# Feed-forward operands of a transformer layer: summed and halved as rows, turned by DMA transposes

## The chip, the cores and the metric

The kernel runs on one core of a Trainium2 chip. The metric is the time of one execution in microseconds on the device; the median of three runs before the change is 1714.22 us (1712.44 to 1714.35). TensorE (PE) multiplies and turns, VectorE (DVE), ScalarE (ACT) and GpSimd (POOL) work element by element, SyncE (SP) issues the DMAs.

## The reference

One layer over 32 batches of 128 rows of 512 numbers in float32: self-attention, cross-attention, feed-forward, each with a layer norm ahead and a residual behind. What the change touches is the last part:

```python
ln_out = layernorm(x, ln3_s, ln3_b)
mlp_out = gelu(ln_out @ w1 + b1) @ w2 + b2      # w1: 512 x 2048, w2: 2048 x 512
return x + mlp_out
```

## The kernel before

Each float32 operand of a product is kept as two float16 parts, HI and LO (the rounded value and what is left of it), and a product is three passes (LO x HI, HI x LO, HI x HI) that add up in PSUM.

The feed-forward part (`mlp`) runs over NM = 8 groups of MB = 4 batches, so 512 rows at a time. Group 0 multiplies plainly, 16 columns-of-128 of w1 (`up`) with the matching rows of w2 (`down`), while the weights are still loaded and split (`first`). Groups 1 to 7 (`steady`, six of them in a loop of two, the last by itself) form their up products with seven half-size products instead of eight: the input, transposed, is cut into four blocks b11, b12, b21, b22 (by half of the features and half of the rows), and the seven operands of a group are B11, B21, B22 and the sums T1 to T4. A group has eight pairs (`up_pair(g, p)`): seven products into bank_a, bank_b (m_ps_x) and bank_c, bank_d (m_ps_h), 42 matmuls, and beside them two `down` of the pair before, 24 matmuls into m_ps_y. VectorE puts the seven products together (`gather`), ScalarE does the gelu and the HI part (`gelu`, `high`), VectorE the LO part (`low`).

The operands of group g + 1 are made while group g runs. VectorE normalizes the four batches in pairs 1 to 4 (`norm`, into xn, rows as they lie: 128 rows on the partitions). TensorE turns each batch with four 128 x 128 transposes (`flip`, L1577) into PSUM: batches 0 and 1 between the two `down` of pair 4, batches 2 and 3 in pair 5. ScalarE copies them into xf (`copy_flip`, L1645). GpSimd makes the four sums t_f from xf (`make_t`, L1858 to L1863). At the end of pair 6 ScalarE casts all seven operands into the HI half of xo (`x_high`, L1656), and VectorE subtracts that from the float32 value into the LO half (`x_low`, L1733). There are two xo, for odd and even groups. The first product of pair 0 of group g + 1 waits for all fourteen.

In group 0 the same steps for group 1 lie between the weights: the flips at k = 7 to 10, `make_t` at k = 11, the operands at k = 13 and 14. GpSimd also makes the sums of weights there (`make_s`).

Every engine runs its instructions in the written order and waits on semaphores; SP's queue holds the loads of rows (`load_x`, `load_res`), the stores and, in group 0, the weights.

Of the kernel before, what the change touches and what calls it, by code (L numbers as in the profile page):

```python
# [8 lines left out]
F32 = mybir.dt.float32  # L9
F32R = mybir.dt.float32r  # L10
F16 = mybir.dt.float16
# [50 lines left out]
def xattn_layer(nc, a, out):  # L62
# [22 lines left out]
    with ExitStack() as top:  # L85
# [150 lines left out]
        def attention(st):  # L236
# [178 lines left out]
            with nc.Block() as block:  # L415
# [822 lines left out]
                def _(pool):  # L1238
# [80 lines left out]
        m_stored = [sem(f"m_stored{b}") for b in range(MB)]  # L1319
        m_names = ("h_done gelu_done gh_done gl_done down_done m_xT_done m_stats_done "  # L1320
                   "m_aggr_done m_stats_seen m_centred m_eps_added m_rstd_done m_xn_done m_y_done m_res_ready "
                   "m_raw_in s_made s_hi_done s_lo_done xf_done t_made xo_hi_done xo_lo_done "
                   "p1_done p26_done p57_done p34_done p1_free b_free c_free d_free c11_made u2_made u34_made")
        m = {name: sem(name) for name in m_names.split()}

        def mlp(st, x_src, dst):
# [24 lines left out]
            u43_s = sb("m_u43_s", [P, 2, H2], F32, st)  # L1351
            xf = sb("m_xf", [P, KC, TF], F32, st)
            t_f = sb("m_t_f", [P, 4, 2, H2], F32, st)
# [11 lines left out]
            B11, B21, T2, T1, T3, B22, T4 = range(7)  # L1365
            X_HALF = {B11: (0, 0), B21: (1, 0), B22: (1, 1)}
            T_OF = {T1: 0, T2: 1, T3: 2, T4: 3}
            S1, S2, S3, S4 = range(4)
# [24 lines left out]
            def x_part(op):  # L1393

                k2, t2 = X_HALF[op]
                return xf[:, 2 * k2:2 * k2 + 2, H2 * t2:H2 * t2 + H2]

# [7 lines left out]
            S_MADE_HERE = {1: 0, 6: 1, 10: 2, 13: 3}  # L1405
            XO_HERE = {13: range(0, 4), 14: range(4, 7)}
            FLIP_HERE = {7: 0, 8: 1, 9: 2, 10: 3}

# [8 lines left out]
            with nc.Block() as block:  # L1417
                @block.sync
                def _(sp):
# [31 lines left out]
                    def first():  # L1451
                        for b in range(MB):
                            load_res(0, b)
                        load_w1(0)
                        for b in (0, 1):
                            load_x(1, b)
                        for j in range(2):
                            pass_pieces(j)
                        load_w1(1)
                        for j in range(2, 6):  # L1460
                            pass_pieces(j)
                        for b in (2, 3):
                            load_x(1, b)
                        for j in range(6, 8):
                            pass_pieces(j)
                        load_w1(2)
                        for j in range(8, FC):
                            pass_pieces(j)
                        load_w1(3)

                        for b in range(GB):
                            sp.wait_ge(stored[b], 16 * 2 * NG)

                    def steady(g, nxt):
                        if nxt:
                            load_x(g + 1, 0)
                            load_x(g + 1, 1)
                        for b in range(MB):
                            store(g - 1, b)
                        for b in range(MB):  # L1480
                            load_res(g, b)
                        if nxt:
                            load_x(g + 1, 2)
                            load_x(g + 1, 3)

                    for b in range(GB):
# [9 lines left out]
                def _(pe):  # L1496
# [27 lines left out]
                    def up_pair(g, p, nxt):  # L1524
# [12 lines left out]
                        if p == 0:  # L1537
                            pe.wait_ge(m["xo_lo_done"], at(g * 7))
                        if nxt and p in (5, 6):
                            pe.wait_ge(m["xf_done"], at(g * MB + 2 * (p - 5) + 1))  # L1540
                        product(g, bank_a, 0, plain(0, 0), B11, "p1_done")
                        pe.wait_ge(m["b_free"], at(q + 1))
                        if nxt and p in (5, 6):
                            pe.wait_ge(m["xf_done"], at(g * MB + 2 * (p - 5) + 2))
                        product(g, bank_b, 0, plain(1, 0), B21)
# [27 lines left out]

                    def flip(g, b):
                        pe.wait_ge(m["m_xn_done"], at((g - 1) * MB + b + 1))
                        for kc in range(KC):
                            last = nc.tensor.transpose(ps_x[b % 2][:, kc * P:(kc + 1) * P],  # L1577
                                                       xn[:, b, kc * P:(kc + 1) * P], ident[:])
                        last.then_inc(m["m_xT_done"], 1)

                    def first():
                        for k in range(FC):
                            up(k)
                            if k >= FIRST_LAG:
                                down(0, k - FIRST_LAG)
                            if k in FLIP_HERE:
                                b = FLIP_HERE[k]
                                if b >= 2:
                                    pe.wait_ge(m["xf_done"], b - 1)
                                flip(1, b)  # L1590

                    def steady(g, nxt):
                        for p in range(NP):
# [5 lines left out]
                            down(g, 2 * p - 2)  # L1599
                            if nxt and p in (4, 5):  # L1600
                                pe.wait_ge(m["p1_free"], at(pair_no(g, p) + 2))
                                flip(g + 1, 2 * (p - 4))
                                pe.wait_ge(m["b_free"], at(pair_no(g, p) + 2))
                                flip(g + 1, 2 * (p - 4) + 1)
                            down(g, 2 * p - 1)
# [7 lines left out]
                def _(act):  # L1613
# [25 lines left out]

                    def copy_flip(g, b):  # L1640

                        act.wait_ge(m["m_xT_done"], at((g - 1) * MB + b + 1))
                        if known(g, 2):
                            act.wait_ge(m["xo_lo_done"], at((g - 1) * 7))
                        nc.scalar.copy(xf[:, :, b * P:(b + 1) * P], ps_x[b % 2][:].rearrange("p (c t) -> p c t", c=KC)  # L1645
                                       ).then_inc(m["xf_done"], 1)

                    def x_high(g, op):

                        if op in T_OF:  # L1650
                            act.wait_ge(m["t_made"], at((g - 1) * 4 + T_OF[op] + 1))
                            src = t_f[:, T_OF[op]]
                        else:
                            act.wait_ge(m["xf_done"], at(g * MB))
                            src = x_part(op)
                        nc.scalar.copy(xo(g)[:, HI, op], src).then_inc(m["xo_hi_done"], 1)  # L1656

# [5 lines left out]
                    def first():  # L1663
                        for k in range(FC):
# [8 lines left out]
                            for n in S_HERE.get(k, ()):  # L1673
                                s_high(n)
                            if k in FLIP_HERE:
                                copy_flip(1, FLIP_HERE[k])
                            for op in XO_HERE.get(k, ()):
                                x_high(1, op)

                    def steady(g, nxt):  # L1680
                        for p in range(NP):
# [3 lines left out]
                            high(g, 2 * p)  # L1685
                            if nxt and p in (4, 5):
                                copy_flip(g + 1, 2 * (p - 4))
                                copy_flip(g + 1, 2 * (p - 4) + 1)
                            gelu(g, 2 * p + 1)
                            high(g, 2 * p + 1)  # L1690
                            if nxt and p == 6:
                                for op in range(7):
                                    x_high(g + 1, op)
# [5 lines left out]
                def _(dve):  # L1699
# [30 lines left out]
                    def x_low(g, op):  # L1730
                        dve.wait_ge(m["xo_hi_done"], at((g - 1) * 7 + op + 1))
                        src = t_f[:, T_OF[op]] if op in T_OF else x_part(op)
                        nc.vector.tensor_tensor(xo(g)[:, LO, op], src, xo(g)[:, HI, op], ALU.subtract  # L1733
                                                ).then_inc(m["xo_lo_done"], 1)
# [16 lines left out]
                    def norm(g, b):  # L1751
# [3 lines left out]
                        if known(g, 2):  # L1755
                            dve.wait_ge(m["m_xT_done"], at(k - MB))
                        nc.vector.scalar_tensor_tensor(
# [38 lines left out]
                    def steady(g, nxt):  # L1796
                        for p in range(NP):
# [12 lines left out]
                            if p == 0:  # L1810
                                output_row(g - 1, 2)
                                output_row(g - 1, 3)
                            if nxt and p == 6:
                                for op in range(7):
                                    x_low(g + 1, op)
# [8 lines left out]
                def _(pool):  # L1824
# [27 lines left out]
                    def make_t(g):  # L1852

                        b11, b12 = xf[:, 0:2, 0:H2], xf[:, 0:2, H2:2 * H2]
                        b21, b22 = xf[:, 2:4, 0:H2], xf[:, 2:4, H2:2 * H2]
                        k = (g - 1) * 4
                        pool.wait_ge(m["xf_done"], at(g * MB))
                        nc.gpsimd.tensor_tensor(t_f[:, 0], b12, b11, ALU.subtract).then_inc(m["t_made"], 1)  # L1858
# [6 lines left out]
                    def first():  # L1865
                        for k in range(FC):
# [4 lines left out]
                            if k in S_MADE_HERE:  # L1871
                                make_s(S_MADE_HERE[k])
                            if k == 11:
                                make_t(1)
# [44 lines left out]
```

## Time and profile before

| | us |
|---|---|
| median of three runs | 1714.22 |
| profiled execution, whole | 1713.72 |
| its span, first to last instruction | 1712.1 |
| TensorE busy | 1646.7 (96%) |
| VectorE busy | 1212.0 (71%) |
| ScalarE busy | 1089.8 (64%) |
| GpSimd busy | 711.3 (42%) |
| mean granted clock of TensorE | 0.994 |

Attention fills the span up to about 1050 us, group 0 of the feed-forward part goes to about 1145 us, and the seven other groups fill the rest. A matmul of the profile overlaps the one before it, so its mean duration is longer than the step from one to the next; where a step is wanted, two start times are subtracted.

### The profile page before, as it was taken

How to read it: one execution, taken by the hardware profiler on the slowest of the kernel's cores; microseconds unless marked ns; L12 is line 12 of the kernel's file. 1: busy time of each engine (PE TensorE's matmuls, PEld its weight loads, DVE VectorE, ACT ScalarE, POOL GpSimd, SP SyncE). 2: the span in 40 equal slices, each digit the busy share in tenths (PEclk: the TensorE clock that was granted, in tenths of full speed). 3: DMA queues.
4: the chain of work that ended last, by engine and by line, in shares of the span. 5: the costliest groups of instructions: out<-in, count | busy, mean ns of one | idle time of the engine just before them, and what ended most of it. 6: DMA issues, size and time to landing. Idle time of an engine off the chain costs nothing. (4 is left out here: it accounts for less than half of the span.)

```text
span 1712.1 us, 43085 instructions
## 1 busy us (share of the span) xinstructions
PE 1646.7 (96%) x14350; PEld 1135.2 (66%) x14350; DVE 1212.0 (71%) x3902; ACT 1089.8 (64%) x3259; POOL 711.3 (42%) x856
## 2 busy tenths in 40 slices
PE   3799999999999999999999997899999999999999
PEld 2567777677776776777767763446666666666665
DVE  6778878787776678888878774786656565666553
ACT  2578778778887888888878874563434344343433
POOL 0365656556565565565655654340202112020210
PEclk9899999999999999999999999999999999999999
DMA  5242223233232233332333313412111010101010
GB/s 163 74 128 90 83 91 95 92 87 100 84 98 69 79 103 104 101 115 97 108 114 103 97 60 115 138 49 75 44 32 56 21 56 19 64 13 63 1 50 25
DMA packets 85392, 135.10 MB, mean 79 GB/s; under 512 B 14208, under 2 KB 22400, under 8 KB 85248
## 3 DMA queue, kind: packets, MB, share of 16 engines
q1 hardware_dynamic: 85248, 133.23, 24.4%
q8 instruction: 84, 1.38, 0.3%
q14 instruction: 60, 0.49, 0.1%
HBM read 108.02 MB, written 25.17 MB: 78 GB/s over the span
## 5 line engine op out<-in xcount | busy, mean ns | idle before, releaser
L1271 POOL TENSOR_TENSOR a_p_s<-a_p_s,a_rcp 128x512 f32<-128x512 f32 x256 | 266.6, 1041 | 402.7 <-DVE a_rcp L899 402.4
L768 ACT ACTIVATE a_p_s<-a_t_s,a_mx 128x128 f32<-128x128 f32 x1024 | 398.8, 397 | 9.1 <-DVE a_mx L890 9.1
L1568 PE MATMUL m_ps_y<-w,m_g_r 128*128 128x512 f16 x1536 | 344.9, 379 | 2.1 <-DVE m_g_r L1703 2.1
L890 DVE CUSTOM_DVE_ANT_0 a_t_s<-a_ps_s,a_m_add 128x128 f32<-128x128 f32 x1024 | 237.0, 287 | 49.8 <-DVE a_ps_s L880 49.4
L1568 PEld LDWEIGHTS m_ps_y<-w,m_g_r 128*128 128x128 f16 x1536 | 150.0, 98 | 169.4 <-DVE m_g_r L1703 3.5
L1626 ACT ACTIVATE m_g_t<-parts,bias_cols,back 128x512 f32<-128x512 f32 x112 | 90.5, 808 | 240.3 <-DVE parts L1727 240.3
L768 ACT ACTIVATION_READ_ACCUMULATOR a_p_s<-a_t_s,a_mx 128x1 f32 x1024 | 198.1, 193 | 0.0
L759 ACT COPY a_pT<-a_ps_t 128x512 f32<-128x512 f32 x256 | 149.0, 582 | 68.5 <-PE a_ps_t L561 68.2
L1703 DVE SCALAR_TENSOR_TENSOR m_g_r<-m_g_t,up_by,m_g_r 128x512 f16<-128x512 f32 x128 | 109.4, 855 | 117.5 <-ACT m_g_r L1637 117.5
L582 PE MATMUL a_ps_q<-a_xT,w 128*128 128x256 f16 x1536 | 190.2, 274 | 0.0
L880 DVE TENSOR_TENSOR a_ps_s<-a_ps_s,a_m_mul 128x512 f32<-128x512 f32 x256 | 173.9, 679 | 19.2 <-PE a_ps_s L552 19.2
L593 PE MATMUL a_ps_q<-w,a_cT 128*128 128x512 f16 x768 | 183.7, 382 | 1.8 <-DVE a_cT L916 1.4
L561 PE MATMUL a_ps_t<-ident,a_p_s 128*128 128x128 f32 x1024 | 155.9, 275 | 9.6 <-POOL a_p_s L1271 9.1
L582 PEld LDWEIGHTS a_ps_q<-a_xT,w 128*128 128x128 f16 x1536 | 148.0, 98 | 23.9 <-issue 6.1
L561 PEld LDWEIGHTS a_ps_t<-ident,a_p_s 128*128 128x128 f32 x1024 | 123.2, 142 | 41.4 <-POOL a_p_s L1271 19.6
L1827 POOL TENSOR_TENSOR m_rstd<-m_mv,eps_t 128x1 f32<-128x1 f32 x28 | 5.4, 191 | 343.0 <-DVE m_mv L1749 343.0
L593 PEld LDWEIGHTS a_ps_q<-w,a_cT 128*128 128x128 f16 x768 | 72.0, 98 | 77.1 <-issue 2.5
L582 PE MATMUL a_ps_c<-a_xT,w 128*128 128x256 f16 x768 | 96.1, 276 | 6.7 <-DVE w L1204 4.8
L1637 ACT ACTIVATE m_g_r<-m_g_t,up_by 128x512 f16<-128x512 f32 x128 | 92.4, 722 | 11.7
L782 ACT ACTIVATE qk<-a_ps_q,bias_cols,back 128x256 f32<-128x256 f32 x128 | 72.1, 563 | 43.6 <-PE a_ps_q L582 42.5
L582 PE MATMUL a_ps_c<-a_encT,w 128*128 128x256 f16 x768 | 94.4, 273 | 1.0 <-issue 0.6
L1518 PE MATMUL m_ps_h<-m_xo_odd,w 128*128 128x256 f16 x768 | 89.6, 274 | 0.0
(151 smaller groups left out, 2953.2 us busy)
## 6 DMA issues: line engine op xcount, KB each, us to landing
w_stage<-in_w SPq DMA_DIRECT2D x64, 256.0 KB, 3.4
a_x_t<-in_x SPq DMA_DIRECT2D x32, 256.0 KB, 2.7
a_res_t<-in_x SPq DMA_DIRECT2D x32, 256.0 KB, 3.2
x_after_self<-a_y_t SPq DMA_DIRECT2D x32, 256.0 KB, 2.1
w_stage<-in_ctx SPq DMA_DIRECT2D x32, 256.0 KB, 3.2
a_x_t<-x_after_self SPq DMA_DIRECT2D x32, 256.0 KB, 2.6
a_enc_t<-in_ctx SPq DMA_DIRECT2D x32, 256.0 KB, 3.6
a_res_t<-x_after_self SPq DMA_DIRECT2D x32, 256.0 KB, 3.0
```

The source lines that it names most:

```text
L561: last = nc.tensor.transpose(ps_t[:, j], p_s[:, n % 2, j], ident[:])
L582: last = nc.tensor.matmul((ps_c if unit == WK else ps_q)[:, 0:GB], weights(g, hw)[:, unit, kc, c * P:(c + 1) * P], xt[:, hx, kc], start=(k ...
L593: last = nc.tensor.matmul(bank, lhs(hx, kc), weights(g, hw)[:, unit, kc], start=(k == 0), stop=(k == len(steps) - 1))
L759: nc.scalar.copy(pT[:, n % KC], ps_t[:]).then_inc(s["pT_copied"], 1)
L768: last = nc.scalar.activation(p_s[:, n % 2, j], t_s[:, n % 2, j], ACT.Exp, scale=-1.0, bias=mx[:, n % 2, j:j + 1], accum_out=sums[:, n % 2 ...
L880: nc.vector.tensor_tensor(ps_s[:, :, c], ps_s[:, :, c], m_mul[:, b].unsqueeze(1).to_broadcast([P, HQ, P]), ALU.mult).then_inc(s["scaled"], 1)
L890: last = nc.vector.tensor_tensor_reduce(out=t_s[:, n % 2, j], in0=ps_s[:, j, c], in1=m_add[:, b], scale=-1.0, scalar=LEAST, op0=ALU.add, o ...
L1271: nc.gpsimd.tensor_tensor(p_s[:, n % 2], p_s[:, n % 2], rcp[:, n % 2].unsqueeze(2).to_broadcast([P, HQ, P]), ALU.mult).then_inc(s["normal" ...
L1568: last = nc.tensor.matmul(ps_y[b][:], g_r[:, k % 4, hg, b * P:(b + 1) * P], w2[hw][:, j // KC, j % KC], start=(k == 0 and x == 0), stop=(k ...
L1626: nc.scalar.activation(g_t[:, k % 2], src, ACT.Gelu_apprx_tanh, bias=bias_cols[:, UP, j:j + 1], scale=back[:, UP, 0:1]).then_inc(m["gelu_d ...
L1637: nc.scalar.activation(g_r[:, k % 4, HI], g_t[:, k % 2], ACT.Copy, scale=up_by[:, SG:SG + 1]).then_inc(m["gh_done"], 1)
L1703: nc.vector.scalar_tensor_tensor(out=g_r[:, k % 4, LO], in0=g_t[:, k % 2], scalar=up_by[:, SG:SG + 1], in1=g_r[:, k % 4, HI], op0=ALU.mult ...
```

## The change

The flips and their copies are gone, and xf with them. `make_t` and the casts read xn, rows as they lie: with the rows on the partitions, b11, b12, b21, b22 are the same blocks, not transposed. `x_high` and `x_low` write HI and LO into a new buffer x_s (128 rows x HI/LO x 2 halves x 4 operands x 256 float16). Then SP turns x_s into xo by DMA transposes (`turn`): the operands go in two batches, four and three; each batch is four DMAs (HI and LO, two halves of 128 partitions), and each DMA turns 8 or 6 blocks of 128 x 128. As x_s holds four operands, the fifth to seventh are written over the first three, after the first batch has landed.

Batch 0 is cast and subtracted at the end of pair 5, batch 1 at the end of pair 6; in group 0 at k = 11 and k = 13, with `make_t` at k = 9. xn is written again only after the last subtraction of the operands before. The diff, cut to these parts:

```diff
+            x_s = sb("m_x_s", [P, 2, 2, 4, H2], F16, st)
-            xf = sb("m_xf", [P, KC, TF], F32, st)
+            BATCH = (range(0, 4), range(4, 7))
                 k2, t2 = X_HALF[op]
-                return xf[:, 2 * k2:2 * k2 + 2, H2 * t2:H2 * t2 + H2]
+                return xn[:, 2 * t2:2 * t2 + 2, H2 * k2:H2 * k2 + H2]
-            XO_HERE = {13: range(0, 4), 14: range(4, 7)}
-            FLIP_HERE = {7: 0, 8: 1, 9: 2, 10: 3}
+            XO_HERE = {11: BATCH[0], 13: BATCH[1]}
...
+                    def turn(g, batch):
+                        ops = BATCH[batch]
+                        sp.wait_ge(m["xo_lo_done"], at((g - 1) * 7 + ops.stop))
+                        sp.sem_inc(m["xo_seen"], 1)
+                        for h in (HI, LO):
+                            for b in range(2):
+                                sp.dma_start_transpose(
+                                    xo(g)[:, h, ops.start:ops.stop, :, b * P:(b + 1) * P].rearrange(
+                                        "p o c t -> p (o c) t"),
+                                    x_s[:, h, b, 0:len(ops)].rearrange("p o f -> p (o f)")
+                                    ).then_inc(xo_turned, 16)
...
                         if p == 0:
-                            pe.wait_ge(m["xo_lo_done"], at(g * 7))
-                        if nxt and p in (5, 6):
-                            pe.wait_ge(m["xf_done"], at(g * MB + 2 * (p - 5) + 1))
+                            pe.wait_ge(xo_turned, at(g * 128))
...
-                            if nxt and p in (4, 5):
-                                pe.wait_ge(m["p1_free"], at(pair_no(g, p) + 2))
-                                flip(g + 1, 2 * (p - 4))
-                                pe.wait_ge(m["b_free"], at(pair_no(g, p) + 2))
-                                flip(g + 1, 2 * (p - 4) + 1)
...
                     def x_high(g, op):
+                        if op == BATCH[0].start and known(g, 2):
+                            act.wait_ge(xo_turned, at((g - 1) * 128))
+                        if op == BATCH[1].start:
+                            act.wait_ge(xo_turned, at((g - 1) * 128 + 64))
...
-                            act.wait_ge(m["xf_done"], at(g * MB))
+                            act.wait_ge(m["m_xn_done"], at(g * MB))
                             src = x_part(op)
-                        nc.scalar.copy(xo(g)[:, HI, op], src).then_inc(m["xo_hi_done"], 1)
+                        nc.scalar.copy(x_s[:, HI, :, op % 4], src).then_inc(m["xo_hi_done"], 1)
...
-                            if nxt and p == 6:
-                                for op in range(7):
+                            if nxt and p in (5, 6):
+                                for op in BATCH[p - 5]:
                                     x_high(g + 1, op)
...
-                            dve.wait_ge(m["m_xT_done"], at(k - MB))
+                            dve.wait_ge(m["xo_lo_done"], at((g - 1) * 7))
...
-                        b11, b12 = xf[:, 0:2, 0:H2], xf[:, 0:2, H2:2 * H2]
-                        b21, b22 = xf[:, 2:4, 0:H2], xf[:, 2:4, H2:2 * H2]
+                        b11, b12 = xn[:, 0:2, 0:H2], xn[:, 2:4, 0:H2]
+                        b21, b22 = xn[:, 0:2, H2:2 * H2], xn[:, 2:4, H2:2 * H2]
-                        pool.wait_ge(m["xf_done"], at(g * MB))
+                        pool.wait_ge(m["m_xn_done"], at(g * MB))
...
-                            if k == 11:
+                            if k == 9:
                                 make_t(1)
```

How it moves the order, first TensorE in pair 4 of an odd group of the loop, before the change (L1568 are down products, L1577 the transposes of xn):

```order
 L1568 MATMUL m_ps_y<-w_0,m_g_r 128x512 x12
 L1601 REGISTER_ALU
 L1575 REGISTER_ALU
 L1577 MATMUL m_ps_x<-ident,m_xn 128x128 x4
 L1575 REGISTER_ALU
 L1577 MATMUL m_ps_x<-ident,m_xn 128x128 x4
 L1561 REGISTER_ALU
 L1568 MATMUL m_ps_y<-w_0,m_g_r 128x512 x12
```

The same place of TensorE after the change (L1583 are the down products now):

```order
 L1537 MATMUL m_ps_h<-m_xo_odd,w_1 128x256 x18
 L1537 MATMUL m_ps_h<-m_xo_odd,w_2 128x256 x6
 L1576 REGISTER_ALU
 L1583 MATMUL m_ps_y<-w_0,m_g_r 128x512 x12
 L1576 REGISTER_ALU
 L1583 MATMUL m_ps_y<-w_0,m_g_r 128x512 x12
```

Between the two sets of down products no transposes are left.

Then SP's queue at the end of an odd group of the loop, after the change (L1425 loads rows to be normalized, L1435 stores, L1485 turns; the number of blocks is the middle one of the shape):

```order
 L1425 DMA m_x_t<-x_after_cross 128x512
 L1481 ISA
 L1485 DMA_TRANSPOSE m_xo_even<-m_x_s 128x8x128 x4
 L1481 REGISTER_ALU
 L1485 DMA_TRANSPOSE m_xo_even<-m_x_s 128x6x128 x4
 L1425 ISA
 L1425 DMA m_x_t<-x_after_cross 128x512
 L1425 ISA
 L1425 DMA m_x_t<-x_after_cross 128x512
 L1435 DMA out<-m_res_t 128x512 x4
```

The eight transposing DMAs have come between the last load of rows for the next group and the first loads for the group after it.

## Rows read from the trace of the kernel before

**Rows 1.** Busy time by stretch: stretch, its length, then each engine's busy time.
```profile
1056.00:1145.00 89.00, 78.55 (x369) 35.42 (x368) 67.71 (x74) 51.36 (x79) 41.61 (x32) 1.00 0.39 128
1145.00:1698.00 553.00, 552.87 (x3761) 369.65 (x3760) 329.40 (x557) 217.59 (x342) 88.51 (x100) 1.00 0.12 38
```

**Rows 2.** Chain of waits, pair 4 of group 1: start, length, what.
```profile
1189.55 2.59 PE m_ps_y L1568 x12
1193.01 2.59 PE m_ps_y L1568 x12
```

**Rows 3.** Chain of waits, pair 6 of group 1 and starts of two pairs behind.
```profile
1206.24 1.97 PE m_ps_x L1518 x18
1208.21 2.62 PE m_ps_h L1518 x24
1210.83 5.18 PE m_ps_y L1568 x24
1216.01 1.97 PE m_ps_x L1518 x18
...
1225.77 1.97 PE m_ps_x L1518 x18
```

**Rows 4.** Lines of TensorE after 1150 us: count, busy, mean ns, idle.
```profile
L1577 PE MATMUL m_ps_x<-ident,m_xn 128*128 128x128 f32 x96 | 12.4, 273 | 0.0
```

**Rows 5.** Timeline of GpSimd, group 1: start, length, instruction, idle before.
```profile
1204.40 1.27 POOL L1858 TENSOR_TENSOR m_t_f<-m_xf 128x512 f32<-128x512 f32 x1 [12.29 <-ACT m_xf L1645]
```

**Rows 6.** Timeline of ScalarE, end of pair 6 of group 1.
```profile
1214.68 1.12 ACT L1656 CAST m_xo_even<-m_xf 128x512 f16<-128x512 f32 x2
```

**Rows 7.** Timeline of VectorE, end of pair 6 of group 1.
```profile
1215.76 1.28 DVE L1733 TENSOR_TENSOR m_xo_even<-m_xf,m_xo_even 128x512 f16<-128x512 f32 x2
1216.96 1.88 DVE L1733 TENSOR_TENSOR m_xo_even<-m_t_f,m_xo_even 128x512 f16<-128x512 f32 x3
```

**Rows 8.** Timeline of SP's queue, start of group 2.
```profile
1237.56 1.89 SPq L1430 DMA_DIRECT2D m_res_t<-x_after_cross  x4
```

**Rows 9.** DMA issues of the whole span: count, KB each, us to landing.
```profile
m_res_t<-x_after_cross SPq DMA_DIRECT2D x32, 256.0 KB, 3.3
...
m_w_raw<-in_w SPq DMA_DIRECT2D x4, 1024.0 KB, 5.9
...
bias_cols<-in_b SPq DMA_DIRECT2D x1, 8.0 KB, 5.0
```

**Rows 10.** Chain of waits, second half of group 0.
```profile
1113.95 0.47 ACT m_xf L1645
...
1119.50 0.57 ACT m_xf L1645
...
1121.53 0.75 DVE m_g_r L1703
...
1125.64 1.67 DVE m_g_r L1703
...
1132.34 6.71 DVE m_xo_odd L1733 x4
...
1145.89 1.46 PE m_ps_x L1518 x6
```

**Rows 11.** Timeline of TensorE, last plain products of group 0.
```profile
1138.48 2.75 PE L1568 MATMUL m_ps_y<-w,m_g_r 128*128 128x512 f16 x12
```

More of the change, by code:

```diff
@@ L1319, in xattn_layer @@
         m_stored = [sem(f"m_stored{b}") for b in range(MB)]
-        m_names = ("h_done gelu_done gh_done gl_done down_done m_xT_done m_stats_done "
+        m_names = ("h_done gelu_done gh_done gl_done down_done xo_seen m_stats_done "
                    "m_aggr_done m_stats_seen m_centred m_eps_added m_rstd_done m_xn_done m_y_done m_res_ready "
-                   "m_raw_in s_made s_hi_done s_lo_done xf_done t_made xo_hi_done xo_lo_done "
+                   "m_raw_in s_made s_hi_done s_lo_done t_made xo_hi_done xo_lo_done "
                    "p1_done p26_done p57_done p34_done p1_free b_free c_free d_free c11_made u2_made u34_made")
         m = {name: sem(name) for name in m_names.split()}
+        xo_turned = sem("xo_turned")
         def mlp(st, x_src, dst):
@@ L1469, in first @@
                         load_w1(3)
+                        turn(1, 0)
+                        turn(1, 1)
                         for b in range(GB):
                             sp.wait_ge(stored[b], 16 * 2 * NG)
+                    def turn(g, batch):
[9 more added lines that the diff above has]
+                                    ).then_inc(xo_turned, 16)
                     def steady(g, nxt):
@@ L1484, in steady @@
                             load_x(g + 1, 3)
+                            turn(g + 1, 0)
+                            turn(g + 1, 1)
                     for b in range(GB):
@@ L1537, in up_pair @@
                         if p == 0:
-                            pe.wait_ge(m["xo_lo_done"], at(g * 7))
-                        if nxt and p in (5, 6):
-                            pe.wait_ge(m["xf_done"], at(g * MB + 2 * (p - 5) + 1))
+                            pe.wait_ge(xo_turned, at(g * 128))
                         product(g, bank_a, 0, plain(0, 0), B11, "p1_done")
                         pe.wait_ge(m["b_free"], at(q + 1))
-                        if nxt and p in (5, 6):
-                            pe.wait_ge(m["xf_done"], at(g * MB + 2 * (p - 5) + 2))
                         product(g, bank_b, 0, plain(1, 0), B21)
@@ L1572, in down @@
                                 last.then_inc(m["down_done"], 1)
[L1574 to L1579, printed above, removed]
                     def first():
@@ L1585, in first @@
                                 down(0, k - FIRST_LAG)
[L1586 to L1590, printed above, removed]
                     def steady(g, nxt):
@@ L1638, in high @@
                                              ).then_inc(m["gh_done"], 1)
[L1640 to L1646, printed above, removed]
                     def x_high(g, op):
+                        if op == BATCH[0].start and known(g, 2):
+                            act.wait_ge(xo_turned, at((g - 1) * 128))
+                        if op == BATCH[1].start:
+                            act.wait_ge(xo_turned, at((g - 1) * 128 + 64))
                         if op in T_OF:
@@ L1674, in first @@
                                 s_high(n)
-                            if k in FLIP_HERE:
-                                copy_flip(1, FLIP_HERE[k])
                             for op in XO_HERE.get(k, ()):
@@ L1685, in steady @@
                             high(g, 2 * p)
-                            if nxt and p in (4, 5):
-                                copy_flip(g + 1, 2 * (p - 4))
-                                copy_flip(g + 1, 2 * (p - 4) + 1)
                             gelu(g, 2 * p + 1)
                             high(g, 2 * p + 1)
-                            if nxt and p == 6:
-                                for op in range(7):
+                            if nxt and p in (5, 6):
+                                for op in BATCH[p - 5]:
                                     x_high(g + 1, op)
@@ L1732, in x_low @@
                         src = t_f[:, T_OF[op]] if op in T_OF else x_part(op)
-                        nc.vector.tensor_tensor(xo(g)[:, LO, op], src, xo(g)[:, HI, op], ALU.subtract
+                        nc.vector.tensor_tensor(x_s[:, LO, :, op % 4], src, x_s[:, HI, :, op % 4], ALU.subtract
                                                 ).then_inc(m["xo_lo_done"], 1)
@@ L1812, in steady @@
                                 output_row(g - 1, 3)
-                            if nxt and p == 6:
-                                for op in range(7):
+                            if nxt and p in (5, 6):
+                                for op in BATCH[p - 5]:
                                     x_low(g + 1, op)
@@ L1852, in make_t @@
                     def make_t(g):
-                        b11, b12 = xf[:, 0:2, 0:H2], xf[:, 0:2, H2:2 * H2]
-                        b21, b22 = xf[:, 2:4, 0:H2], xf[:, 2:4, H2:2 * H2]
+                        b11, b12 = xn[:, 0:2, 0:H2], xn[:, 2:4, 0:H2]
+                        b21, b22 = xn[:, 0:2, H2:2 * H2], xn[:, 2:4, H2:2 * H2]
                         k = (g - 1) * 4
-                        pool.wait_ge(m["xf_done"], at(g * MB))
+                        pool.wait_ge(m["m_xn_done"], at(g * MB))
+                        if known(g, 2):
+                            pool.wait_ge(m["xo_lo_done"], at((g - 1) * 7))
                         nc.gpsimd.tensor_tensor(t_f[:, 0], b12, b11, ALU.subtract).then_inc(m["t_made"], 1)
```

## The prediction

> **What bounds the kernel now.** I read the busy times by stretch first [rows 1]. From 1145 us to 1698 us TensorE is busy 552.87 of 553.00 us at a granted clock of 1.00: seven of the eight groups of the feed-forward part run on a full TensorE, and there only work taken off TensorE, or a new wait of it, moves the end. In the 89 us ahead of it (the first group, in which weights are still split) TensorE is busy 78.55 us, VectorE 67.71, and the chain of waits runs through several engines.
>
> The chain of waits of one ordinary pair of a steady group comes second [rows 3]: 1.97 us of products into m_ps_x, 2.62 into m_ps_h, 5.18 of down products, then the next pair, 9.77 us later (1216.01 - 1206.24). In the pair of [rows 2] the down products stand in two halves: the first ends at 1189.55 + 2.59 = 1192.14, the second starts at 1193.01. Those 0.87 us hold the eight transposes of L1577. They occur in two pairs of six groups; the lines of TensorE count 96 such transposes after 1150 us [rows 4], which is 12 gaps of eight.
>
> **The change part by part.**
>
> *Removed, on the path.* 12 gaps x 0.87 us = 10.4 us. Nothing covers them, TensorE being full, so all of it counts. The waits of TensorE for m_xf_done around them go too and cost nothing today.
>
> *Removed, off the path.* ScalarE's copies of the turned rows (L1645), four in a steady group. ScalarE is busy 217.59 of 553 us there [rows 1]; worth nothing by itself.
>
> *Same work at other places.* Seven casts of ScalarE and seven subtractions of VectorE per group keep their number and size; four are made a pair earlier. GpSimd's four sums start when the last normalized row is ready and no longer after the copies; today they run at 1204.40 [rows 5], a pair too late for casts at the end of pair 5 but for that. I cost these moves at nothing in the steady groups: what hides them is the idle of ScalarE, VectorE (329.40 of 553) and GpSimd (88.51). Were the cover gone, it would be one VectorE operation slowed beside GpSimd from 0.75 to 1.67 us [rows 10], with the down product that needs it a pair later.
>
> *Added: the transposing DMAs and two waits.* Per group four DMAs of 256 KB (batch 0, four operands) and four of 192 KB (batch 1, three), all behind each other on SP's queue. I call T0 and T1 the time from the last subtraction of a batch to its last byte. Two waits hang on them: ScalarE's cast of the fifth operand waits for T0 (the buffer is used twice), with the casts, then m_p_s and the gelu of pair 7 queued behind it, for which VectorE waits; and TensorE's first product of the next group waits for T1, with everything of TensorE behind it.
>
> The room comes from [rows 3, 6, 7]. Casts start 8.44 us after their pair (1214.68 - 1206.24), subtractions 9.52 us (1215.76 - 1206.24), 0.60 to 0.63 us each. Batch 0 after pair 5 is so ready at 9.52 + 4 x 0.60 + 0.08 = 12.0 us, or 2.2 us into pair 6; batch 1 casts at 8.44 in pair 6: room for T0 6.2 us. Batch 1 is ready at 9.52 + 1.88 = 11.4 us, 1.6 us into pair 7, and the next group starts at 9.77: room for T1 8.1 us. If T0 is over 6.2, what counts is the sum: 2.2 + T0 + 3.0 (cast to last subtraction) + T1 against two pairs, 19.5, so T0 + T1 up to 14.3. TensorE loses what is above, per group; at 14.3 + 1.74 (two gaps) = 16.0 the gain of a steady group is used up.
>
> No transposing DMA stands in this trace, so I bound T0 and T1. Low end: four plain copies of 256 KB, issued in 1.89 us [rows 8], each landing 3.3 us after its issue [rows 9]: 3 x 0.47 + 3.3 = 4.7 us for either batch. Upper end: the copy of a bias whose 2048 numbers of 4 bytes go one by one lands in 5.0 us [rows 9]. If every 256-byte row of a 128-column block costs as much as one such number, a DMA of batch 0 has 1024 of them, 2.5 us, T0 = 10.0; with 768 of them T1 = 7.5. [...] I take the row nearest in bytes and queue: 1024 KB in one plain copy land in 5.9 us [rows 9], so T0 = 5.9, and T1 = 4.7. Both fit: no new wait in the steady groups, though T0 by 0.3 us only.
>
> [...]
>
> *First group.* Its chain [rows 10] passes three of ScalarE's copies (0.47 us for the first), about 2 us with their waits, then 6.71 us in which VectorE does four subtractions at 1.68 us, slowed beside GpSimd's sums, against 0.60 in a steady group [rows 7]. Both go or shrink. But the sums of GpSimd now lie beside two weight splits, and two waits for DMAs come in. Worked through: the ninth to eleventh step start about 1 us earlier, batch 0 is subtracted by about 1128, turned by 1133.9, batch 1 subtracted 2.4 us on (0.56 + 1.88), turned by 1141.0. Today TensorE has done its plain products at about 1141.1 (1138.48 + 2.6) [rows 11] and runs freely from 1145.89 less 1.3 us, 1144.6 (the twelve products before its wait, two thirds of the 1.97 of [rows 3]). So up to 3.6 us to gain; at T0 = 10.0, T1 = 7.5 the same sum gives 1147.9, a loss of 3.3. I take 2.0 us, a little over half of the gain, since every engine's order moves there.
>
> *Sum.* 10.4 + 2.0 = 12.4 us. The profiled execution took 1713.72 us, a span of 1712.1 and 1.6 around it, 0.5 under the median of the runs shown. 1713.7 - 12.4 = 1701.3: I predict 1701 us.
>
> **The rivals.**
>
> *The transposing DMAs are issued or moved by 256-byte rows (slower).* T0 + T1 = 17.5 is 3.2 us over the room, against 1.74 gained: 6 x 1.5 = +9, with the first group +3: 1713.7 + 12 = 1726 us. It decides from T0 + T1 = 16.0 on. [...] Against it: the 2048 numbers of [rows 9] include a fixed part that I have charged to every piece, so it is an upper reading; halving it leaves no stall.
>
> *Much slower DMAs.* If SP's time for an issue (0.47 us for 128 rows [rows 8]) goes by rows, a DMA of batch 0 costs 8 x 0.47 = 3.8 us, of batch 1 2.8: with 3.3 - 0.5 behind the last issue T0 = 18, T1 = 14. That is 17.7 us over the room, 16 net; 6 x 16 + 14 = +110: about 1824 us. Nothing in the rows speaks for it except that nothing excludes it.
>
> *No gain: another engine fills the gaps.* If the pairs 4 and 5 were held by ScalarE or VectorE anyway, the 10.4 us would turn into waits of TensorE: 1712 us with the first group. Against it: pairs 6 and 7 do the same work without transposes and run at 9.77 us, with all casts in one of them [rows 3].
>
> **How the numbers follow.** No stall: 0.54, 1701 us, by itself 1696 to 1706 (the first group from 3.6 down to -3, a small stall of T0's). By rows: 0.28, 1726, but spread from 1708 to 1732 as T0 + T1 goes from 15 to 18.5. Much slower: 0.12. No gain: 0.06. A measurement can tell 0.2%, 3.4 us, from no change. Faster: 0.54 and the low edge of the second case, 0.58; same: the last case and 0.06 of the second, 0.12; slower: 0.30. The range 1697 to 1727 holds most of the first two cases and the last, some 0.8.
>
> **What would show it.** Right: no TensorE matmul on m_xn, every pair 9.77 us, TensorE without idle from pair 0 of the second group on, and landings of the transposing DMAs that put T0 under 6.2 and T1 under 8.1. Wrong: idle of TensorE at each group's first product, put down to a DMA into m_xo; or ScalarE idle ahead of the cast of the fifth operand, put down to a DMA, which is harmless alone. If SP's transposing issues are long and back to back, the second mechanism holds; if they are short and the landing is late, the queue itself is slow. A first group that does not end before 1145 would take 2 us from the sum.

## The result and the profile after

The changed kernel takes 1718.22 us (median of 14 runs), the kernel before 1712.89 us beside it (14 runs): ratio 1.0038, 95% interval 1.0028 to 1.0047, so 0.4% slower where 1701 us was forecast. Its profiled execution took 1717.88 us, a span of 1716.1.

Busy time by stretch after the change, the answer to [rows 1] (stretch, its length, TensorE matmul and weight load, VectorE, ScalarE, GpSimd, granted clock, DMA share, GB/s):

```profile
1056.00:1145.00 89.00, 76.85 (x337) 32.83 (x335) 65.08 (x74) 48.93 (x73) 40.31 (x32) 0.96 0.46 135
1145.00:1698.00 553.00, 541.92 (x3635) 356.81 (x3636) 327.22 (x551) 204.92 (x317) 90.67 (x100) 0.99 0.24 59
```

TensorE, full before, now has 11 us of gaps in the second stretch. Where they are, the timeline of TensorE in the changed kernel shows; these are three of the seven first products of a group (start, length, what, in brackets the idle before it and what ended it):

```profile
1146.54 3.46 PE L1537 MATMUL m_ps_x<-m_xo_odd,w 128*128 128x256 f16 x18 [4.42 <-DMA m_xo_odd<-m_x_s]
...
1228.62 3.61 PE L1537 MATMUL m_ps_x<-m_xo_even,w 128*128 128x256 f16 x18 [2.12 <-DMA m_xo_even<-m_x_s]
...
1310.17 2.14 PE L1537 MATMUL m_ps_x<-m_xo_odd,w 128*128 128x256 f16 x18 [1.59 <-DMA m_xo_odd<-m_x_s]
```

The four behind them idle 1.67, 1.35, 1.87 and 0.94 us. Each is a wait for a transposing DMA. The transposes on TensorE and their gaps [rows 2, 4] are gone, as they should be: pairs 4 and 5 now take 9.77 us as pair 6 did in [rows 3]. What they gave back, the group starts take.

The way from one group to the next, by the chain of waits of the changed kernel (start, length, what; pieces of "issue" left out):

```profile
1279.29 1.97 PE m_ps_x L1537 x18
...
1288.96 0.51 DVE m_x_s L1722
...
1291.24 1.29 DVE m_x_s L1722 x2
...
1292.62 1.26 SPq L1485
...
1295.28 1.33 SPq L1485
...
1296.65 3.21 DMA m_xo_odd<-m_x_s
...
1299.96 0.63 ACT m_x_s L1650
...
1301.82 0.70 DVE m_x_s L1722
...
1302.60 1.21 SPq L1485
...
1306.53 3.60 DMA m_xo_odd<-m_x_s
...
1310.17 2.14 PE m_ps_x L1537 x18
```

Pair 5 starts at 1279.29, pair 6 so at 1289.06. Batch 0 is subtracted at 1292.53 (1291.24 + 1.29), 3.5 us into pair 6, where 2.2 was forecast. T0 runs to the landing at 1299.86 (1296.65 + 3.21): 7.3 us. Batch 1 is subtracted 2.7 us after that, at 1302.52, and T1 runs to 1310.13: 7.6 us. 3.5 + 7.3 + 2.7 + 7.6 = 21.1 us against the 19.5 of two pairs: 1.6 us, the idle above. At the last group's start T0 is 7.4 and T1 6.8, and TensorE idles 0.94 us; at the second of the three above one issue of 2.62 us is part of a T0 of 8.6. Over all seven starts T0 is 7.3 to 8.6 us, T1 6.8 to 7.6, and their sum 14.2 to 15.5.

How the 4.0 us between the spans (1716.1 - 1712.1) come about, by starts of pair 1: from SP's first load of the feed-forward part to pair 1 of the second group 107.3 us (1158.14 - 1050.83) against 103.5 (1155.67 - 1052.14), +3.8. From there to pair 1 of the next group 82.1 (1240.22 - 1158.14) against 79.9, +2.2. The five groups behind it take 398.9 us (1639.10 - 1240.22) against 399.4 (1634.95 - 1235.54), -0.5. The end, -0.2. And the attention, which the change does not touch, was 1.3 us shorter in this execution, which is between executions and not the change's. So the first group came out 5.8 us over its forecast (+3.8 instead of -2.0), and the six groups from there to pair 1 of the last one 12.1 us over theirs (+1.7 instead of -10.4).

The 82.1 us hold more than the one idle: eight pairs of 9.77 us are 78.2, the idle makes 80.3, and 1.8 us are left. Busy time of TensorE in the changed kernel, right behind the idle of 2.12 us (columns as above):

```profile
1228.60:1235.00 6.40, 6.38 (x43) 5.00 (x44) 1.87 (x4) 0.37 (x1) 0.00 (x0) 0.73 0.22 82
```

The granted clock is 0.73 in that stretch, and the 18 products take 3.61 us where they take 2.14 behind the idle of 1.59 us. That idle of 2.12 us cost 1.8 us beyond its length, the one of 1.59 us nothing.

### The profile page after: what moved, and what is told of

It is laid out like the page before. It is cut to its first block and busy times, and to the rows that moved or that the text cites. A ratio compares the mean times of both kernels' runs of the same rounds, so it can differ in the third digit from the quotient of the medians.

```text
span 1716.1 us, 42869 instructions
## 1 busy us (share of the span) xinstructions
PE 1637.6 (95%) x14238; PEld 1122.7 (65%) x14238; DVE 1209.8 (70%) x3902; ACT 1077.1 (63%) x3231; POOL 712.2 (41%) x856
## 5 line engine op out<-in xcount | busy, mean ns | idle before, releaser
L1583 PE MATMUL m_ps_y<-w,m_g_r 128*128 128x512 f16 x1536 | 345.5, 381 | 4.5 <-DVE m_g_r L1692 4.5
L1583 PEld LDWEIGHTS m_ps_y<-w,m_g_r 128*128 128x128 f16 x1536 | 150.7, 98 | 176.1 <-DVE m_g_r L1692 6.0
L1692 DVE SCALAR_TENSOR_TENSOR m_g_r<-m_g_t,up_by,m_g_r 128x512 f16<-128x512 f32 x128 | 103.1, 806 | 99.2 <-ACT m_g_r L1635 99.1
```

Source lines behind the costliest of these rows:

```text
L1583: last = nc.tensor.matmul(ps_y[b][:], g_r[:, k % 4, hg, b * P:(b + 1) * P], w2[hw][:, j // KC, j % KC], start=(k == 0 and x == 0), stop=(k ...
L1692: nc.vector.scalar_tensor_tensor(out=g_r[:, k % 4, LO], in0=g_t[:, k % 2], scalar=up_by[:, SG:SG + 1], in1=g_r[:, k % 4, HI], op0=ALU.mult ...
```

## The experiments

The theory drawn from this result (theory A of the first expectation): a chain of batch 0, T0, cast, T1 and the first product of the next group, 1 to 2 us longer than the two pairs beside it. The rivals: the transposing DMAs are limited by what they move; the idle is set elsewhere; the loss is the first group's.

**The wait for T0 taken away.** The fifth to seventh operand get a place of their own, in bytes that only the attention uses (the norm and bias rows of its stages):

```diff
-                        if op == BATCH[1].start:
-                            act.wait_ge(xo_turned, at((g - 1) * 128 + 64))
-                        nc.scalar.copy(x_s[:, HI, :, op % 4], src).then_inc(m["xo_hi_done"], 1)
+                        buf, i = x_buf(HI, op)
+                        nc.scalar.copy(buf[:, :, i], src).then_inc(m["xo_hi_done"], 1)
```

> The fifth to seventh operand get a place of their own, so that their casts no longer wait for the first batch of transposing DMAs. Theory A (a chain: batch 0 ready, T0 = 7.4 to 8.5 us, cast, T1 = 6.8 us, then TensorE's first product): ScalarE's wait for a DMA is gone, batch 1 is ready some 1.6 us into pair 7 and lands near 8.5 us into it, TensorE's idle of 0.9 to 2.1 us at each group's start goes, steady groups fall from about 79.9 to 78.2 us, the first group ends some 3 us earlier: about 1703 us. Rival B (the transposing DMAs are limited by what they move, so that two batches in flight slow each other): T1 grows by what the wait saved, TensorE still idles, 1715 us or more.

Measured: 1701.51 us (4 runs) against 1712.41, ratio 0.9939 (0.9922 to 0.9955). SP's queue and the chain of waits of this kernel, around the same boundary as the second of the three above:

```profile
1205.46 6.38 SPq L1496 DMA_TRANSPOSE m_xo_even<-m_x_s  x4
1213.73 2.54 SPq L1496 DMA_TRANSPOSE m_xo_even<-m_x_h  x2
1216.31 2.62 SPq L1496 DMA_TRANSPOSE m_xo_even<-m_x_l  x2
```

```profile
1211.67 1.97 PE m_ps_x L1548 x18
...
1221.43 1.96 PE m_ps_x L1548 x18
```

Batch 1 (x_h, x_l) is issued at 1213.73, 2.1 us into pair 7, and the next group starts at 1221.43 without a gap: that group took its eight pairs of 9.77 us, 78.1 us by TensorE's timeline (1221.27 - 1143.14). The second group starts 92.1 us after SP's first load of the feed-forward part (1143.14 - 1051.03) instead of 95.7 (1146.54 - 1050.83). Idle is left at three of seven starts, 0.81, 0.62 and 0.33 us.

Rival B can be read only in the first group: at five of the six starts after the second group's batch 0 has landed before batch 1 is issued (1213.68 and 1213.73 here). In the first group batch 1 is issued at 1136.58 while batch 0 lands until 1138.43; T0 is 7.5 us there against 8.0 in the changed kernel, and batch 1 takes 6.5 us from issue to landing against 6.7. So rival B falls there. At those six starts T1 is 8.4 and 8.1 us at the two starts that idle 0.62 and 0.33 us, where the changed kernel had 7.6 and 7.3, and 6.6 at the other four. The chain through the one buffer held the gain: against the kernel before, the first group (up to pair 1) is 1.5 us shorter and the six groups from there 9.3 us, near the 2.0 and 10.4 of the prediction.

**GpSimd's residual additions late.**

```diff
+                        if nxt:
+                            pool.wait_ge(m["xo_lo_done"], at(g * 7 + BATCH[0].stop))
                         for b in range(MB):
                             residual(g, b)
```

> GpSimd's four residual additions wait until batch 0 is subtracted. Theory A: the first subtraction of VectorE in batch 0 falls from 1.76 to 0.68 us, batch 0 is ready 1.2 us earlier, and as it lies on the chain TensorE's idle at each of six group starts shrinks by about 1.1 us: about 1711 us. Rival: the additions then slow other VectorE operations on the same chain, or the idle is set elsewhere: 1717 to 1719 us.

Measured: 1708.23 us (10 runs), ratio to the kernel before 0.9973 (0.9964 to 0.9983); 10 us under the change, more than expected. First the changed kernel, GpSimd's timeline and VectorE's subtractions from xn by lines (count | busy, mean ns | idle), then the subtractions of this kernel:

```profile
1202.23 5.85 POOL L1824 TENSOR_TENSOR m_res_t<-m_res_t,bias_row 128x512 f32<-128x512 f32 x4
```

```profile
L1722 DVE TENSOR_TENSOR m_x_s<-m_xn,m_x_s 128x512 f16<-128x512 f32 x18 | 18.3, 1040 | 0.0
```

```profile
L1722 DVE TENSOR_TENSOR m_x_s<-m_xn,m_x_s 128x512 f16<-128x512 f32 x18 | 11.8, 684 | 0.0
```

With the sums moved ahead, the residual additions behind them on GpSimd fell on 1202 to 1208 us, on the first subtraction of batch 0. Six of the 18 subtractions took 1.08 us more, (18.3 - 11.8) / 6, and that lay on the chain. Of the 9.5 us of idle at the six starts after the second group's 0.66 us are left, 0.37 and 0.29 at two of them; the slow products behind 2.12 us of idle are gone too, so the gain is larger than the 1.1 us a start that I had counted. The second group's start is no better: TensorE idles 5.06 us there. So the stall at those six starts needed both, the one buffer and the late batch 0: with either taken away, at most 0.62 us is left at a start.

**The same DMAs without transposing.** Each copies its 256 or 192 KB from the buffer into the operands as it lies; the kernel leaves out the turning, so its output is not the layer's.

```diff
-                                sp.dma_start_transpose(
-                                    xo(g)[:, h, ops.start:ops.stop, :, b * P:(b + 1) * P].rearrange(
-                                        "p o c t -> p (o c) t"),
-                                    x_s[:, h, b, 0:len(ops)].rearrange("p o f -> p (o f)")
+                                sp.dma_start(xo(g)[:, h, ops.start:ops.stop, b], x_s[:, h, b, 0:len(ops)]
```

> The same eight DMAs a group move the same bytes between the same buffers, but do not transpose (so the products get operands that are not turned). Theory A (transposing is what costs: 1.3 us of SP for each DMA against 0.4 to 0.5 of a plain one): T0 about 4.5 us, T1 about 4.5, no idle of TensorE, about 1702 us. Rival (short runs from SBUF to SBUF cost this in any form): 1716 to 1720 us.

Measured: 1702.96 us (4 runs), ratio 0.9946 (0.9929 to 0.9963). SP's time for one DMA, in ns, least, median and most, in the changed kernel and in this one, each with the times from issue to landing of all 56:

```profile
L1485 SPq DMA_TRANSPOSE m_xo_odd<-m_x_s x32: 1211/1294/1991, 1129.2 to 1626.2; - x32
...
DMA to landing us min/median/max: 2.7/3.2/4.8
```

```profile
L1485 SPq DMA_DIRECT2D m_xo_odd<-m_x_s x32: 593/642/706, 1131.2 to 1609.4; - x32
...
DMA to landing us min/median/max: 2.4/2.6/4.9
```

No start after the second group's waits for a DMA any more; at the second group's 1.99 us are left. T1 falls to 4.5 us as expected, T0 only to 5.6 in the first group and 6.4 to 7.3 later, which is more than the 4.5 expected and more than the 5.9 of the prediction. The sum of 10.1 to 11.9 us fits. So the bytes and the place of the DMAs were affordable; that they transpose was not. A plain DMA of this shape holds SP 0.64 us, a transposing one 1.29, twice as long.

**Fewer and more transposing DMAs.** One DMA a batch (buffers laid out so that 32 or 24 blocks follow each other), then eight:

```diff
-                        for h in (HI, LO):
-                            for b in range(2):
-                                sp.dma_start_transpose(
...
+                        sp.dma_start_transpose(
+                            xo(g)[:, ops.start:ops.stop].rearrange("p o h c (b t) -> p (o h c b) t", b=2),
+                            x_s[:, 0:len(ops)].rearrange("p o h c b q -> p (o h c b q)")).then_inc(xo_turned, 16)
```

> Each batch is turned by one transposing DMA of 32 or 24 blocks instead of four of 8 or 6; buffers are laid out for it. Theory P (SP's 1.2 to 1.3 us is a price per DMA, as 6 blocks cost as much as 8): T0 near 4.5 us, T1 near 4.5, no idle of TensorE, about 1702 us. Rival Q (a price per block, hidden in the spread): SP holds for about 5 us in one piece, T0 and T1 stay, 1716 to 1720 us.

Measured: 1708.81 us (10 runs), ratio 0.9980 (0.9970 to 0.9989). Between the two theories. SP's time for one of these, and the landings of both batches in the first group by the chain of waits:

```profile
L1491 SPq DMA_TRANSPOSE m_xo_odd<-m_x_s x8: 3603/4222/4919, 1128.5 to 1613.9; - x8
```

```profile
1128.48 6.76 DMA m_xo_odd<-m_x_s
...
1137.90 5.47 DMA m_xo_odd<-m_x_s
```

T0 is 6.9 and T1 5.6 us in that group, against 8.0 and 6.8 with four DMAs. A single DMA of 32 blocks holds SP for well over 1.3 us, so P does not hold as I put it; but T0 and T1 do get shorter, so Q doesn't either. At two later starts T1 is 7.3 and 7.1 us, and TensorE still idles 2.00 and 1.81 us. Eight blocks more cost 1.3 us (6.76 - 5.47), about 0.16 us for each block of 128 x 128.

The other direction: each of the four DMAs is cut into two, of 4 blocks each in batch 0 and of 4 and 2 blocks in batch 1:

```diff
+                        half = (len(ops) + 1) // 2
                         for h in (HI, LO):
                             for b in range(2):
-                                sp.dma_start_transpose(
+                                for i, j in ((0, half), (half, len(ops))):
+                                    sp.dma_start_transpose(
```

> Each batch is turned by eight DMAs of 4 (2 or 1) blocks instead of four. With one DMA a batch T0 was 6.9 and T1 5.5 us in the first group, with four 7.9 and 6.8. Theory V (what counts is the volume, about 0.17 us per block of 128 x 128, and a further DMA costs some 0.4 us): T0 about 9.5, T1 about 8.5, TensorE idles some 3 us more at each of seven group starts, about 1740 us. Rival P (each DMA costs SP 1.25 us whatever its size): T0 about 13, T1 about 12, some 9 us more at each start, about 1785 us.

Measured: 1792.64 us (4 runs), ratio 1.0462 (1.0446 to 1.0478). SP's time for one, and TensorE's timeline at the same boundary as before:

```profile
L1487 SPq DMA_TRANSPOSE m_xo_odd<-m_x_s x64: 1189/1267/1977, 1130.4 to 1699.2; - x64
```

```profile
1247.70 4.02 PE L1539 MATMUL m_ps_x<-m_xo_even,w 128*128 128x256 f16 x18 [10.98 <-DMA m_xo_even<-m_x_s]
```

A DMA of 4 or 2 blocks holds SP as long as one of 8 or 6: 1.27 us against 1.29. V falls, P holds for small DMAs: there is a floor near 1.2 us (1.19 the least here, 1.21 with four DMAs a batch), and the large DMAs (24 and 32 blocks; none between 8 and 24 was run) cost by their size. At 3.6 us for 24 blocks, 0.15 a block, 8 blocks come to 1.2 us, an estimate that equals the floor. So one DMA of 32 blocks holds SP about as long (4.8 to 5.5 us) as four of 8 (5.2 and more), one of 24 blocks less (3.6) than four of 6 (5.1). T0 in the first group is 11.8 us, TensorE idles 9.9 us and more at each start, and its products behind that take 3.4 to 4.0 us.

**The first group a step earlier.**

```diff
-            XO_HERE = {11: BATCH[0], 13: BATCH[1]}
+            XO_HERE = {10: BATCH[0], 12: BATCH[1]}
```

> Only the first group is changed: batch 0 is cast and subtracted at k = 10 and batch 1 at k = 12, one step earlier each. Theory A (the end of the first group is the chain batch 0, T0, cast, T1): the first product of the second group starts some 3 us earlier, the steady groups stay: about 1714 us. Rival (the first group ends by its weights and plain products): at most 1 us, 1717 us.

Measured: 1715.57 us (10 runs, 1710.13 to 1724.58), ratio 1.0022 (1.0007 to 1.0037). Chain of waits of the changed kernel in the first group, then of this one:

```profile
1125.64 3.50 DVE m_x_s L1722 x4
...
1143.67 2.83 DMA m_xo_odd<-m_x_s
...
1146.54 3.46 PE m_ps_x L1537 x18
```

```profile
1121.94 6.72 DVE m_x_s L1722 x4
...
1143.88 2.83 DMA m_xo_odd<-m_x_s
...
1146.76 2.14 PE m_ps_x L1537 x18
```

The subtractions start 3.7 us earlier but run beside GpSimd's sums of weights and take 6.72 us instead of 3.50; the second group starts when it did. TensorE's timeline of this kernel shows its last plain products, which are now as late as the operands:

```profile
1143.88 2.75 PE L1583 MATMUL m_ps_y<-w,m_g_r 128*128 128x512 f16 x12
1146.76 2.14 PE L1537 MATMUL m_ps_x<-m_xo_odd,w 128*128 128x256 f16 x18
```

The idle of 4.42 us at that start is gone, but the start is no earlier. A step earlier, ScalarE's cast of the fifth operand stands ahead of two gelus of the plain products, and its wait for T0 holds these up too, as ScalarE's timeline shows:

```profile
1137.34 0.62 ACT L1650 CAST m_x_s<-m_t_f 128x512 f16<-128x512 f32 x1 [9.42 <-DMA m_xo_odd<-m_x_s]
```

TensorE idles 2.42 us for the gelu behind it, at 1139.73. So the expected 3 us did not come. From SP's first load to pair 1 the profile has 105.0 us instead of 107.3, which fits the faster products behind the start (2.14 us instead of 3.46); the gain of some 2.6 us between the medians agrees, but its spread is too wide to settle it.

**Together.** One DMA a batch, late additions, first group early, with the one buffer of the change:

> One DMA a batch, residual additions of GpSimd late, and the first group's batches a step earlier, with the one buffer of the change. Theory A (all three lie on one chain, so their gains add until TensorE no longer idles): the idle at odd groups' starts (up to 2.0 us with one DMA alone) goes, 78.2 us a steady group, the first group 3 us shorter: about 1701 us. Rival (the waits for T0 limit anyway): 1707 us, as with one DMA alone.

1704.42 us (4 runs), ratio 0.9952 (0.9936 to 0.9967): idle of 0.39 and 0.69 us at two starts is left for a DMA. That lies between theory and rival: the three gains over the change are 9.4, 10.0 and 2.7 us by themselves and 13.8 together, as little idle is left to take. And the place of its own, late additions, first group early, four DMAs a batch:

> Place of its own for the fifth to seventh operand, residual additions late, and the first group's batches a step earlier; four DMAs a batch. Theory A: no idle of TensorE at any group's start, about 1699.5 us. Rival (the place of its own alone has already taken all there is): 1701.5 us.

1701.10 us (5 runs), ratio 0.9931 (0.9917 to 0.9944). Busy time by stretch of this kernel:

```profile
1145.00:1690.00 545.00, 544.56 (x3677) 359.38 (x3675) 322.70 (x558) 207.35 (x321) 85.39 (x100) 1.00 0.23 59
```

TensorE is full again, no group waits, and the time is that of the place of its own alone within the spread: the rival held, and the place of its own is enough by itself. It beats the kernel before by 11 us and the change by 17. What is left is in the first group, where TensorE idles 2.82 us before down products at 1112 us; I put that down to VectorE slowed beside GpSimd's four sums, which run from 1106.80 to 1113.53. The last run moved these:

```diff
                             if k == 9:
+                                pool.wait_ge(stage_used, mlp_split(split_here(8)[-1]))
                                 make_t(1)
```

> The best version so far, and GpSimd's four sums of the first group wait until VectorE has split the weights of step 8. Theory A (with TensorE no longer idle at the second group's start, the idle of 2.8 us before the down products at 1112 us, put down to VectorE slowed beside these sums, is what the first group still loses): that idle shrinks by 2 us or so and the second group starts that much earlier: about 1699.5 us. Rival (the sums then slow the next steps of VectorE as much): 1701 us or more.

1703.45 us (5 runs, 1700.21 to 1704.35), ratio 0.9945 (0.9931 to 0.9958): no gain. TensorE's timeline of this kernel has the idle elsewhere:

```profile
1129.59 5.30 PE L1594 MATMUL m_ps_y<-w,m_g_r 128*128 128x512 f16 x12 [3.03 <-DVE m_g_r L1702]
```

The sums now run from 1111.53 to 1118.27, and VectorE's operations beside them take up to 1.75 us there; the second group starts 2.6 us later than without the wait (1145.48 against 1142.88). The sums slowed VectorE at both places tried (1.75 us for an operation that takes 0.74 in the median, at either); the rival held.

## Why the prediction was wrong, point by point

- *The gaps removed, 10.4 us.* Right. The 0.87 us gaps of [rows 2] are gone, and where no wait takes their place (the place of its own) a steady group falls from 79.9 to 78.1 us.
- *"T0 = 5.9, and T1 = 4.7."* The failed step. With four DMAs T0 measured 7.3 to 8.6 and T1 6.8 to 7.6 us, a sum of 14.2 to 15.5 where I took 10.6. I took the row nearest in bytes, a plain copy of 1024 KB [rows 9]; but SP's time for a DMA, 0.47 us in [rows 8], was 1.3 us here, four times in each batch, with a landing of 2.8 to 3.6 behind the last. The upper bound held for T0 (10.0), and T1 passed its 7.5 once, by 0.1; the sum lies between the bounds, nearer to the upper one. Even the plain copies of these bytes had a T0 of 6.4 to 7.3 in the steady groups.
- *"I cost these moves at nothing in the steady groups."* Failed too, on the same chain. I looked at the four sums of GpSimd being made earlier and not at the four residual additions behind them, which fell onto VectorE's first subtraction: batch 0 was ready 3.5 us into pair 6 instead of 2.2. The cover was gone, as the text allowed for, but the operation slowed was not one with a pair of room, it was the head of the new chain.
- *The room, 14.3 us for the sum, and the chain through cast and buffer.* Right in its form: with the measured pieces it gives the idle of 1.6 us where it was found, and breaking the chain gave the gain. Of the 1.6 us at that start the sum over 14.3 makes 0.6 (14.9), the late batch 0 makes 1.3, and 0.3 come off as cast to subtraction took 2.7 instead of 3.0.
- *The first group, 2.0 us of gain.* Wrong in sign: 3.8 us longer up to pair 1. Counted from SP's first load, batch 1 landed at 95.7 us instead of the 88.9 worked out: batch 0 was subtracted 2.4 us late (78.3 instead of 75.9), T0 of 8.0 and T1 of 6.8 added 2.1 each, and the cast 0.2. The 2.4 us fit the four sums that slow VectorE at another place, but no run separates them. The slow products behind the idle are no part of the difference, as the kernel before had them too (3.45 us behind 2.68 of idle).
- *The rivals.* The first one (slower, deciding from a sum of 16.0) is the mechanism that came, at a smaller size: 1718 us instead of 1726. Its reason was another: not rows of 256 bytes but a price for each small DMA (one of 4 blocks held SP as long as one of 8), and a landing behind the last DMA that its sum did not have. Its price halved, 1.25 us per DMA of batch 0, is near the 1.29 measured; "halving it leaves no stall" left that landing out. The second rival looked at the right place, SP's time for an issue, with three times the price (3.8 us). The volume cost 0.16 us for a block of 32 KB, some 200 GB/s, an estimate from the two landings with one DMA a batch (6.76 - 5.47); SP's 1.29 us for 8 blocks and 1.27 for 4 did not go by it.
- *What would show it.* The mark named, idle of TensorE at a group's first product put down to a DMA into m_xo, and SP's issues long and back to back, is what the trace shows.

## What to carry to other kernels

Work taken off a full engine is a gain only if the thing that replaces it fits into the time between the last input and the first use; write that time as one chain, with every wait of a buffer used twice in it, before pricing the work. A buffer used twice in such a chain puts two transfer times in a row, and a second place for the data takes one of them out. When an engine's work is moved ahead, look at what stands behind it in its queue: that moves too, and it may slow the head of the chain (here 1.76 us for a subtraction instead of 0.68).

## What the hardware showed that I had not expected

A transposing DMA held SP for 1.2 to 1.35 us as a rule, whether it turned 2, 4, 6 or 8 blocks of 128 x 128, and for 3.6 to 5.5 us at 24 and 32 blocks; a plain DMA of the bytes of 6 or 8 blocks held it 0.64 us. Some single issues took 1.7 to 2.6 us: six of the 56 in the changed kernel, one in each of six groups. During each of the six the profile has a 16 KB packet of an instruction queue in flight, during the 50 others three times; that the one delays the other is not shown. TensorE behind an idle of 2.12 us ran at a granted clock of 0.73, its 18 products in 3.61 us instead of 2.14. And VectorE's operations on two operands in SBUF took up to 1.76 us instead of 0.7 while GpSimd added or subtracted beside them; those with an operand in PSUM did not, as this line of the changed kernel shows (least, median and most, in ns), seven of whose 56 ran beside GpSimd:

```profile
L1716 DVE TENSOR_TENSOR parts<-m_ps_h,m_u_s x56: 680/692/693, 1153.0 to 1702.3; 128x512 f32<-128x512 f32 x56
```
